# Each engine's pipeline gets written orders for its first and last steps, and VectorE takes some of GpSimd's splits

## The edit

The helper that walks the stages now takes three parts: a written list for the first four steps (fill), the old skewed lists from step 4 to 31, and a written list for the steps after (drain). All five engines have such lists, and the weights' preparation stands in the fill lists at places of its own. VectorE does five operations of GpSimd's for batches 30 and 31. Two waits of VectorE are other ones. Of the lists, the parts spoken of below are kept.

```diff
+FILL = 4
+ENDS_FIRST, ENDS_LAST = 0, 2
...
+    def at_ends(self):
+
+        return self.c < ENDS_FIRST or self.c >= B - ENDS_LAST
...
-def steps_of(eng, stages, after_first):
-    first, last = min(s[-1] for s in stages), max(s[-1] for s in stages)
-    for constants in after_first.get(None, ()):
-        constants()
-    for t in range(first, B + last):
+def steps_of(eng, stages, fill, drain):
+    for stage, *norm, n in fill:
+        stage(*norm, *batch(n))
+    for t in range(FILL, B):
         for stage, *norm, skew in stages:
             if 0 <= t - skew < B:
-                b = Batch(t - skew)
-                stage(*norm, b)
-                if b.is_first:
-                    for constants in after_first.get(stage, ()):
-                        constants()
+                stage(*norm, Batch(t - skew))
+    for stage, *norm, n in drain:
+        stage(*norm, Batch(B + n))
+def batch(n):
+    return () if n is None else (Batch(n),)
...
-            steps_of(sp, [(load_x, 0), (load_adj, 1), (store, 6)], {None: (load_w0,), load_adj: (load_ident, load_w1_w2, load_l2, load_l3)})
+            stages = [(load_x, 0), (load_adj, 1), (store, 6)]
+            fill = [
+                (load_w0, None), (load_adj, 0), (load_x, 0), (load_adj, 1), (load_ident, None), (load_w1_w2, None),
+                (load_adj, 2), (load_l3, None), (load_l2, None), (load_x, 1), (load_x, 2), (load_x, 3),
+            ]
+            drain = [
+                (store, -6), (load_adj, -1), (store, -5), (store, -4), (store, -3), (store, -2), (store, -1),
+            ]
+            steps_of(sp, stages, fill, drain)
...
+            fill = [
+                (l0_y, 0), (l0_az, 0), (sums_g, None), (beta_w2, None), (l1_s, 0), (qk, None), (l0_dn_rows, 0),
+                (wva, None), (l0_y, 1), (l1_sx, 0), (l0_az, 1), (l1_r, 0), (bva, None), (l1_s, 1), (l1_v, 0),
+                (l0_dn_rows, 1), (l0_y, 2), (l1_y, 0), (l1_sx, 1), (l0_az, 2), (l1_r, 1), (l2_tr, 0), (l1_s, 2),
...
+                (l2_w_rows, -1), (l2_v, -1), (l3_y01, -2), (l3_p2, -2), (l3_tr, -1), (l3_p1, -2), (l3_y2, -1),
+                (l3_si_rows, -1), (l3_y01, -1), (l3_p2, -1), (l3_p1, -1),
+            ]
+            steps_of(pe, stages, fill, drain)
...
-            steps_of(act, stages, {None: (high_w0,), l0_z: (high_w1, high_g), l1_sxh: (high_w2, high_w3)})
+            fill = [
+                (high_w0, None), (l0_split_x, 0), (l0_split_at, 0), (l0_split_at, 1), (l0_z, 0), (l0_hbl, 0),
+                (l0_hbh, 0), (high_w1, None), (l1_sh, 0), (l0_split_x, 1), (l0_dn_rows, 0), (l0_x1, 0),
...
+                (high_w2, None), (l1_sxh, 1), (l1_x2, 0), (l1_x2mh, 0), (l2_x2th, 0), (l1_r1, 1), (l1_r1h, 1),
+                (l2_q, 0), (l1_sq, 1), (l1_sh, 2), (high_w3, None), (l2_exp, 0),
+            ]
...
+            steps_of(act, stages, fill, drain)
...
+                if b.follows(1):
+                    ready(dve, s_cntmax, Batch(b.number() - 1))
...
-                ready(dve, s_smm, b)
+                dve.wait_ge(s_sh, b.count(KN, KN))
...
+            def l0_x1l(b):
+                if b.at_ends():
+                    ready(dve, s_x1h, b)
+                    low(x1l[:, :, :], x1[:, :, :], x1h[:, :, :]).then_inc(s_x1l, 1)
+            def l1_ul(b):
+                if b.at_ends():
+                    ready(dve, s_uh, b)
+                    low(ul[:, :, :], u[:, :, :], uh[:, :, :]).then_inc(s_ul, 1)
+            def l3_alpha(b):
+                if b.at_ends():
+                    ready(dve, s_el, b)
+                    v.tensor_tensor(al[:, :, :], al[:, :, :], at[:, b.slot(RING), :, :], ALU.mult).then_inc(s_al, 1)
+            def l3_all(b):
+                if b.at_ends():
+                    ready(dve, s_alh, b)
+                    low(all_[:, :, :], al[:, :, :], alh[:, :, :]).then_inc(s_all, 1)
+            def l3_z3l(b):
+                if b.at_ends():
+                    ready(dve, s_z3h, b)
+                    low(z3l[:, :, :], z3, z3h[:, :, :]).then_inc(s_z3l, 1)
...
-            steps_of(dve, stages, {None: (low_w0,), l0_h: (gamma_w2, beta_rows, bv_rows), l0_zl: (low_w1, centre_g, beta_w2),
-                                   l1_sxl: (scaled_qk, wva, biases), l1_u: (split_w2,), l1_t: (split_w3,)})
...
+            fill = [
+                (low_w0, None), (l0_h, 0), (l0_edge_floor, 0), (l0_h, 1), (l0_zl, 0), (gamma_w2, None),
+                (l0_edge_recip, 0), (beta_rows, None), (l0_edge_high, 0), (l0_degree, 0), (l0_degree_recip, 0),
+                (bv_rows, None), (l0_edge_low, 0), (l0_r, 0), (l0_edge_floor, 1), (l0_t, 0), (beta_w2, None),
+                (row_stats, 0, 0), (mean_var, 0, 0), (l0_dn, 0), (l0_edge_recip, 1), (l0_dn_floor, 0),
...
+                (l0_edge_low, 3), (l3_x3tl, 0), (shift, 1, 1), (l0_degree, 3), (l0_degree_recip, 3),
+                (split_w3, None), (l0_r, 3), (l0_t, 3), (row_stats, 0, 3), (l2_x2tl, 1), (l3_sji, 0), (l1_x2ml, 1),
...
+                (l3_t, -2), (row_stats, 3, -2), (mean_var, 3, -2), (l3_sji, -1), (l3_y2l, -1), (shift, 3, -2),
+                (l3_leaky, -1), (l3_alpha, -1), (l3_all, -1), (l3_row_sum, -1), (l3_row_recip, -1), (l3_z3, -1),
+                (l3_z3l, -1), (l3_r, -1), (l3_t, -1), (row_stats, 3, -1), (mean_var, 3, -1), (shift, 3, -1),
+            ]
+            steps_of(dve, stages, fill, drain)
...
             def l3_alpha(b):
-                ready(pool, s_el, b)
-                g.tensor_tensor(al[:, :, :], al[:, :, :], at[:, b.slot(RING), :, :], ALU.mult).then_inc(s_al, 1)
+                if not b.at_ends():
+                    ready(pool, s_el, b)
+                    g.tensor_tensor(al[:, :, :], al[:, :, :], at[:, b.slot(RING), :, :], ALU.mult).then_inc(s_al, 1)
 
...
-            steps_of(pool, stages, {l0_split_at: (low_g,)})
+            fill = [
...
+                (rstd, 3, -2), (l3_y0b, -1), (add_eps, 3, -1), (rstd, 3, -1),
+            ]
+            steps_of(pool, stages, fill, drain)
```

More of the change, by code:

```diff
@@ L651, in _ @@
             ]
-            steps_of(pe, stages, {l0_y: (sums_g, beta_w2), l0_az: (qk,), l0_dn_rows: (wva, bva)})
+            fill = [
+                (l0_y, 0), (l0_az, 0), (sums_g, None), (beta_w2, None), (l1_s, 0), (qk, None), (l0_dn_rows, 0),
+                (wva, None), (l0_y, 1), (l1_sx, 0), (l0_az, 1), (l1_r, 0), (bva, None), (l1_s, 1), (l1_v, 0),
+                (l0_dn_rows, 1), (l0_y, 2), (l1_y, 0), (l1_sx, 1), (l0_az, 2), (l1_r, 1), (l2_tr, 0), (l1_s, 2),
+                (l2_q, 0), (l2_agg, 0), (l2_v, 0), (l2_w_rows, 0), (l1_v, 1), (l0_dn_rows, 2), (l0_y, 3),
+                (l1_sx, 2), (l1_y, 1), (l0_az, 3), (l3_tr, 0), (l1_r, 2), (l2_tr, 1), (l3_y2, 0), (l1_s, 3),
+                (l2_q, 1), (l2_agg, 1), (l3_si_rows, 0), (l2_v, 1),
+            ]
+            drain = [
+                (l2_w_rows, -3), (l1_v, -2), (l3_y01, -4), (l1_y, -2), (l0_dn_rows, -1), (l1_sx, -1), (l3_p2, -4),
+                (l3_tr, -3), (l1_r, -1), (l2_tr, -2), (l3_p1, -4), (l2_q, -2), (l3_y2, -3), (l2_agg, -2),
+                (l2_v, -2), (l2_w_rows, -2), (l3_si_rows, -3), (l1_v, -1), (l3_y01, -3), (l3_p2, -3), (l1_y, -1),
+                (l3_tr, -2), (l3_p1, -3), (l2_tr, -1), (l3_y2, -2), (l2_q, -1), (l2_agg, -1), (l3_si_rows, -2),
+                (l2_w_rows, -1), (l2_v, -1), (l3_y01, -2), (l3_p2, -2), (l3_tr, -1), (l3_p1, -2), (l3_y2, -1),
+                (l3_si_rows, -1), (l3_y01, -1), (l3_p2, -1), (l3_p1, -1),
+            ]
+            steps_of(pe, stages, fill, drain)
         @block.scalar
@@ L875, in _ @@
             nc.scalar.preload_act_table_set("natural_log_exp_and_others")
-            steps_of(act, stages, {None: (high_w0,), l0_z: (high_w1, high_g), l1_sxh: (high_w2, high_w3)})
+            fill = [
+                (high_w0, None), (l0_split_x, 0), (l0_split_at, 0), (l0_split_at, 1), (l0_z, 0), (l0_hbl, 0),
+                (l0_hbh, 0), (high_w1, None), (l1_sh, 0), (l0_split_x, 1), (l0_dn_rows, 0), (l0_x1, 0),
+                (l0_x1h, 0), (l0_z, 1), (l0_hbh, 1), (l0_split_at, 2), (l1_sxh, 0), (l0_split_x, 2),
+                (high_g, None), (l0_hbl, 1), (l1_r1, 0), (l1_sq, 0), (l1_r1h, 0), (l1_sh, 1), (l0_dn_rows, 1),
+                (l0_x1, 1), (l1_uh, 0), (l0_x1h, 1), (l0_split_x, 3), (l0_z, 2), (l0_hbl, 2), (l0_hbh, 2),
+                (high_w2, None), (l1_sxh, 1), (l1_x2, 0), (l1_x2mh, 0), (l2_x2th, 0), (l1_r1, 1), (l1_r1h, 1),
+                (l2_q, 0), (l1_sq, 1), (l1_sh, 2), (high_w3, None), (l2_exp, 0),
+            ]
+            drain = [
+                (l0_dn_rows, -2), (l0_x1, -2), (l3_alh, -5), (l0_x1h, -2), (l3_y01, -5), (l0_split_at, -1),
+                (l1_uh, -3), (l0_z, -1), (l3_z3h, -5), (l0_hbl, -1), (l2_x3, -4), (l1_sxh, -2), (l0_hbh, -1),
+                (l1_x2, -3), (l3_x3th, -4), (l1_x2mh, -3), (l2_x2th, -3), (l1_r1, -2), (l3_y2h, -4), (l1_sq, -2),
+                (l1_r1h, -2), (l2_q, -3), (l1_sh, -1), (l3_exps, -4), (l2_exp, -3), (l0_x1, -1), (l3_out, -5),
```

(117 more changed lines are left out.)

## The computation

```python
x = layernorm(x + relu(concat([x, (adj @ x) / max(deg, EPS)]) @ W.T))              # layer 0
h = layernorm(relu(hconv(x, adj, W1, b1))) * gamma + beta                           # layer 1, 512 hidden
x = layernorm(x + hconv(h, adj, W2, b2) + x)       # hconv: Dn * H @ (Be * (H.T @ (x @ W.T))) + b, H = adj != 0
q, k = split(x @ Wqk); w = rowdot(q, adj @ k) / 16                                  # layer 2
x = layernorm(x + softmax(w) * (x @ Wv))
e = leaky_relu(sj + si + ab)                       # sj, si: two columns of x @ Wv + bv     layer 3
alpha = adj * exp(e); T = alpha / rowsum(alpha)
x = layernorm(x + relu(x @ Wk[0] + T @ x @ Wk[1] + T @ T @ x @ Wk[2] + bk.sum(0)))
```

## Where the time went without the edit

| what | value |
|---|---|
| time, median of 3 runs | 939.39 us (938.65 to 939.93) |
| the profiled execution's own time / its span | 940.25 us / 938.5 us |
| TensorE busy | 898.4 us, 96% of the span |
| VectorE / ScalarE / GpSimd busy | 81% / 74% / 63% |
| TensorE busy from 0 to 20, 20 to 40, 40 to 60, 60 to 80, 80 to 100 us | 11.21, 15.86, 15.75, 17.33, 19.69 us |
| TensorE busy from 120 to 840 us | all 720 us |
| TensorE busy from 880 to 900, 900 to 910, 910 to 920, 920 to 930, 930 to 939 us | 17.20, 7.22, 6.93, 6.98, 0.56 us |
| mean granted TensorE clock | 0.979 of full |

### Its profile

One profiled execution on the slowest core, in us unless ns is written; L12 is line 12 of the kernel. 1 busy time (PEld: TensorE's weight loads), 2 busy tenths in 40 slices (PEclk: granted clock), 3 DMA queues, 4 the chain that ended last, 5 costly groups with the idle time before them and its releaser, 6 DMA issues.

```text
span 938.5 us, 20794 instructions
## 1 busy us (share of the span) xinstructions
PE 898.4 (96%) x6628; PEld 851.5 (91%) x6628; DVE 760.1 (81%) x3209; ACT 694.3 (74%) x1606; POOL 590.9 (63%) x709
## 2 busy tenths in 40 slices
PE   6689999999999999999999999999999999999974
PEld 4688999999999999999999999999999999999863
DVE  5568888898888888988888898888889888888762
ACT  3557778788777878877778888777778877777642
POOL 2345576666767776666676666667676676776532
PEclk9889999999999999999999999999999999999986
DMA  7101111110111111101111110011111011100000
GB/s 260 46 1 35 36 46 47 45 46 15 34 46 45 47 46 47 28 31 35 46 46 46 46 46 13 35 46 46 46 47 46 18 34 42 35 24 12 13 12 22
DMA packets 20668, 38.91 MB, mean 41 GB/s; under 512 B 2641, under 2 KB 3153, under 8 KB 20561
## 3 DMA queue, kind: packets, MB, share of 16 engines
q1 hardware_dynamic: 20560, 37.60, 12.9%
HBM read 29.21 MB, written 8.39 MB: 40 GB/s over the span
## 4 chain that ended last, share of the span: by engine, by line
PE 91%; DVE 3%; ACT 2%; POOL 1%; issue 1%; DMA 1%; SPq 1%; POOLq 0%; ACTq 0%; DVEq 0%
PE bank L382 86%; PE bank L408 3%; PE bank L401 2%; DMA b_half<-in_b 1%; DVE norm_bn L887 0%; DVE t L1149 0%; POOL al L1326 0%; POOL all L1295 0%; POOL z3l L1295 0%; ACT bank L770 0%; DVE sxl L906 0%; SPq L338 0%; ACT x L659 0%; DVE bank L1251 0%; DVE w3l L906 0%
## 5 line engine op out<-in xcount | busy, mean ns | idle before, releaser
L1306 POOL TENSOR_TENSOR norm_va<-norm_mv,eps_ln 128x2 f32<-128x2 f32 x96 | 33.1, 357 | 154.9 <-DVE norm_mv L894 154.8
L659 ACT ACTIVATE x<-t,norm_shift,norm_rstd 128x256 f32<-128x256 f32 x128 | 70.0, 594 | 28.1 <-DVE norm_shift L901 26.2
L1313 POOL TENSOR_TENSOR norm_rstd<-norm_va,root 128x2 f32<-128x2 f32 x128 | 88.2, 696 | 3.0
L906 DVE TENSOR_TENSOR zl<-bank,zh 128x256 fp32r<-128x256 f32 x64 | 27.1, 425 | 64.5 <-ACT t L659 64.3
L382 PE MATMUL bank<-w3h,x3th 128*128 128x258 f32 (+1 forms) x256 | 73.0, 367 | 1.8 <-DVE y L1258 1.8
L1295 POOL TENSOR_TENSOR all<-al,alh 128x512 fp32r<-128x512 f32 x32 | 41.5, 1298 | 45.3 <-ACT alh L659 45.3
L382 PE MATMUL bank<-w3h,x3tl 128*128 128x258 f32 (+1 forms) x256 | 67.2, 344 | 0.0
L382 PE MATMUL bank<-w3l,x3th 128*128 128x258 f32 (+1 forms) x256 | 67.0, 343 | 0.0
L659 ACT ACTIVATE x<-qv,norm_shift,norm_rstd 128x256 f32<-128x256 f32 x64 | 35.0, 594 | 41.9 <-DVE norm_shift L901 41.9
L1326 POOL TENSOR_TENSOR al<-al,at 128x512 f32<-128x512 f32 x32 | 41.7, 1304 | 36.4 <-DVE al L1224 36.4
L770 ACT ACTIVATE bank<-bank,cols 128x256 f32<-128x256 f32 x128 | 51.6, 442 | 16.9 <-PE bank L382 16.9
(11 more groups left out here) (204 smaller groups left out, 3590.4 us busy)
## 6 DMA issues: line engine op xcount, KB each, us to landing
xm<-in_xm SPq DMA_DIRECT2D x32, 257.0 KB, 2.7
xt<-in_xt SPq DMA_DIRECT2D x32, 256.0 KB, 3.7
at<-in_at SPq DMA_DIRECT2D x32, 256.0 KB, 3.0
out<-xo SPq DMA_DIRECT2D x32, 256.0 KB, 3.2
w_raw<-in_w SPq DMA_DIRECT2D x1, 768.0 KB, 7.1
x<-in_w_l SPq DMA_DIRECT2D x1, 512.0 KB, 3.5
w_raw<-in_w SPq DMA_DIRECT2D x1, 512.0 KB, 5.3
xo<-in_w SPq DMA_DIRECT2D x1, 512.0 KB, 5.2
```

The lines of the kernel that those rows point to most:

```text
L659: return nc.scalar.activation(out, src, ACT.Identity, **kw)
L906: return v.tensor_tensor(out, whole, f(high), ALU.subtract)
L1306: g.tensor_tensor(norms[n].va[:, :], norms[n].var, (eps_quarter if n == 1 else eps_ln)[:, :], ALU.add).then_inc(norms[n].s_va.sem, 1)
L1313: g.tensor_tensor(norms[n].rs[:, :], norms[n].var if n == HIDDEN else norms[n].va[:, :], root[:, :], ALU.pow).then_inc(norms[n].s_rs.sem, 1)
```

## On the chip

The kernel now needs 1.2% less time.

The changed kernel takes 927.98 us (median of 5 runs, 925.5 to 930.54) against 939.39 us (938.6 to 939.93): the ratio is 0.9883, with a 95% interval of 0.9861 to 0.9905, so 11.4 us less. The profiled execution of the changed kernel took 930.54 us, the longest of its five, and its span is 928.8 us; so the two traces differ by 9.7 us only.

What follows compares the result with a forecast made beforehand. TensorE is never idle in the middle, so only the two ends can give time: fill waits 4, drain 3.5 and clock 1.5 us sum to 9 us, from 939.4 to 930.4 us, range 924.5 to 936.5 us.

Steps and rivals of the forecast that it cites:

- Idle time in the fill: First 100 us: TensorE idles about 20 us; three waits of 6.5 us together answer to the change, 4 us counted as gain.
- three waits of TensorE: In the fill: waits of 2.4, 2.1 and 2.0 us, 6.5 us together, part of which comes back as another wait.
- TensorE's new order differs little: In the fill: TensorE's order nearly the old, but batch 0's adjacency product goes ahead of two layer-1 weight products; no own size.
- ScalarE's weight copies: In the fill: ScalarE's large splits for layer 2 and 3 weights come behind those TensorE needs for batch 1; no own size.
- The risk named in the forecast: VectorE's in-order list holds back the first batches, fill waits return doubled and take the drain's gain: 942.4 us; slower 0.06.
- Clock in the fill: A fill stretch at about half clock, 6.41 us busy of 7: some of about 3 us comes back, 1.5 us counted.
- Drain: Serial layer 3, last two batches: six GpSimd operations of about 1.29 us become VectorE's of 0.70 us, 3.5 us gained.

## Looking back

### Why the prediction was right in its total and off in its terms

The main cause is the fill: with the new fill lists of all five engines alone, and the old end, the kernel took 929.63 us beside 939.92 us, 10.3 us less, where the whole change brought 11.4. In the traces before and after, the fill gives 9.74 us: TensorE's idle time in it is 4.95 us shorter, and its same matmuls are busy 4.79 us less at a higher granted clock. The forecast of 930.4 us held the measured 927.98 us in its range of 924.5 to 936.5, but its 9 us were made of other parts than the chip's. That the total came within 2.4 us is in part luck, as too little for the fill and too much for the drain cancelled in part.

**Idle time in the fill: right in kind, counted at 4 us, measured 4.95.** The forecast said that three waits of TensorE (2.4, 2.1 and 2.0 us) would go and that part would come back. In the trace they fell from 6.5 to 0.7 us, the first product began 1.4 us later, and a new wait of 1.3 us stands ahead of the product with batch 0's adjacency matrix. A fourth wait, of 2.0 us for a split on VectorE, went too, and the forecast had not named it. TensorE's idle time up to the same point of the work fell from 20.17 to 15.22 us. The reason given for two of the waits, that the adjacency product of batch 0 comes ahead of the products that prepare the layer-1 weights and those of the query and key weights come later, fits the runs: with all new fill lists but TensorE's the kernel took 941.12 us beside 940.34, no gain (ratio 0.9985 to 1.0018), and waits of 2.4 and 2.3 us were back. The third, of 2.0 us for a copy on ScalarE, stayed away in that run, as the forecast's later weight copies on ScalarE would have it. TensorE's fill list was changed as a whole, so no run shows the adjacency product's place alone.

**"TensorE's new order differs little": its list and the others' work only together.** The forecast named TensorE's order and ScalarE's weight copies as separate gains. Their times are not separable: TensorE's new fill list alone made the kernel slower, 945.74 against 939.92 us. In its trace, of a run of 941.74 us, TensorE waited 3.5 us for ScalarE and 2.7 us ahead of the adjacency product; the 4 us that most of its runs lose beyond that, at a lower mean clock (0.974 against 0.980), are not explained. The lists of ScalarE, VectorE and GpSimd alone took 949.66 against 940.1 us, as ScalarE stood in line for a load that the old load order brings late. The risk named in the forecast, that an in-order list holds back the first batches (942.4 us), is real, but came only where the lists did not match.

**Clock in the fill: the term that was mis-sized, 1.5 us counted, 4.79 us measured.** The forecast read one stretch at half clock as worth about 3 us and took half of it. There were three stretches, from 14.6 to 18.0, 28.0 to 31.5 and 41.6 to 51.8 us (granted 0.55, 0.53 and 0.50), and each began within 1.6 us after one of the three waits. After the change one such stretch is left, between 37 and 41 us, and the same 491 matmuls were busy 73.98 instead of 78.77 us. A second trace with the same fill lists gave 73.49. That the low clock costs time by itself was shown apart: the old kernel with 24 useless matmuls in four waits kept a granted clock of 1.00 through the fill and took 935.99 against 940.1 us; in its trace the same 491 matmuls were busy 71.8 us, and TensorE's waits were no shorter when the useless ones are counted in. The Trainium skill, in "TensorE: Matmul & The Clock Gate", Part 1, says that the default state is throttled and that activity releases the throttle; the trace agrees, since useless activity brought the clock from 0.91 to 1.00 over that part of the kernel.

**Drain: 3.5 us counted, 2.3 to 2.8 measured.** The forecast replaced six GpSimd operations of 1.29 us, on the serial layer 3 of the last two batches, by VectorE's of 0.70. Their new time is right: alpha's product and the two low parts take 0.68 to 0.70 us in batches 30 and 31. But not all six stayed on the chain. In the last batch a copy on ScalarE, or TensorE's own 24 matmuls, ends later than the low part of alpha. With the operations moved and nothing else changed the kernel took 937.12 us, 2.8 less; with the drain's new orders as well 937.61, so the orders bring nothing that was measured. In the pair of traces the lead even shrank from 10.2 us at the first softmax to 7.4 at the last before it came back to 9.7 at the end. The forecast left TensorE's clock out of the drain, where it moves between traces: those 24 matmuls took 6.69 us with the clock at half for a part of them (granted 0.67), and the same matmuls in the kernel with the operations moved alone ran at 1.00. The trace of the changed kernel is that of its slowest run, so what the clock costs the drain in the median stays open.

**Sum.** Fill 10.3 and drain 2.3 us, measured apart, make 12.6; together they made 11.4, which the intervals allow. The forecast's 5.5 us for the fill (4 + 1.5) were too few, and its 3.5 us for the drain too many.

### What to carry to other kernels

When a saturated kernel can only gain at its ends, count the fill's idle time twice: once as waits, and once as the stretches at half clock that begin behind some of them, by what the same matmuls take at either level. Orders of in-order engines form one schedule: change loads, copies and products together, since each half alone was slower or no faster here. Moving work from a slow engine to a faster one shortens a chain only until the next branch that joins there ends last.

### What was not expected of the hardware

Waits of 2.0 to 2.4 us were followed by TensorE's half clock within 1.6 us three times in the fill, and filling four waits with useless products was worth 4.1 us. The length of the wait alone does not decide: after one of 2.04 us in the same trace the granted clock stayed at 1.00.

The rows give the granted clock as 1.00 from the start, yet the first product starts at the other pace in the kernel before, in the changed one and in the one with added products: its pairs of 128x512 matmuls start 0.85 us apart, as do two pairs late in the kernel before in a stretch at half clock (918.87 and 919.72 us), where such pairs at full clock start 0.46 to 0.48 us apart (from 893.87 us in the changed kernel). So the granted clock of the rows leaves out that first stretch.

The same changed kernel took from 925.5 us, at a mean granted clock of 0.994, to 930.54 us, at 0.989: a spread of 5 us. The kernel before spread over 1.3 us in the runs beside it, though over 6.8 us (937.3 to 944.1, 13 runs) in another comparison.

VectorE's operations that moved can be slowed by GpSimd. The low part of u (layer 1's hidden values) took these times on VectorE in the changed kernel (min, median, max in ns), and the slow one started while GpSimd was at work; VectorE first, then GpSimd:

```profile
L961 DVE TENSOR_TENSOR ul<-u,uh x2: 658/1206/1755, 852.3 to 878.5; 128x512 fp32r<-128x512 f32 x2
```

```profile
878.51 1.75 DVE L961 TENSOR_TENSOR ul<-u,uh 128x512 fp32r<-128x512 f32 x1
```

```profile
878.45 1.27 POOL L1496 TENSOR_TENSOR y<-y,bk_sum 128x512 f32<-128x512 f32 x1
```

GpSimd's operation ended at 879.72 us, and VectorE's ended 0.54 us later (880.26), nearly as if it had begun only then. The same distance is in two more traces: 0.54 us with the operations moved alone, where this operation took 1.29 us, and 0.55 with the drain's new lists, where it took 1.76. In the changed kernel it stood on the chain, and TensorE waited 1.5 us for it. The Trainium skill, in "SBUF — State Buffer", Who interferes with whom, says that a VectorE instruction with two SBUF inputs contends with a GpSimd instruction that reads SBUF, and that the order of issue decides which of the two blocks; the trace agrees, with 1755 ns for the operation that began 0.06 us after GpSimd's, against 658 ns. No run here took this collision away alone, so its price in the whole time stays open.
